# Attention over values as pairs of 64-row products in two row groups

**Trace summary.** One profiled execution on the slowest core, in us unless ns is written; L12 is line 12 of the kernel. 1 busy time (PEld: TensorE's weight loads), 2 busy tenths in 40 slices (PEclk: granted clock), 3 DMA queues, 4 the chain that ended last, 5 costly groups with the idle time before them and its releaser, 6 DMA issues.

```text
span 1871.2 us, 36854 instructions
## 1 busy us (share of the span) xinstructions
PE 1760.0 (94%) x15111; PEld 1469.9 (79%) x15111; DVE 1188.4 (64%) x2671; ACT 847.1 (45%) x1852; POOL 386.4 (21%) x276
## 2 busy tenths in 40 slices
PE   6999899899999999999999999999999975799998
PEld 6999788678778877877787788778778853599998
DVE  3444444475846766674677577476756656688887
ACT  2355453344345344434543544454344321377776
POOL 0156200040014004000400310040022004133333
PEclk9999999999999999999999999999999986799999
DMA  8058643243243324334242433233233200000000
GB/s 321 0 204 317 242 158 136 71 180 123 102 158 136 126 78 166 128 113 155 97 155 71 178 119 129 97 154 136 87 139 136 91 9 1 1 19 18 19 21 21
DMA packets 43615, 215.71 MB, mean 115 GB/s; under 512 B 4332, under 2 KB 12232, under 8 KB 22472
## 3 DMA queue, kind: packets, MB, share of 16 engines
q1 hardware_dynamic: 43136, 213.40, 30.5%
q10 hardware_dynamic: 328, 0.18, 0.0%
HBM read 188.01 MB, written 25.56 MB: 114 GB/s over the span
## 4 chain that ended last, share of the span: by engine, by line
PE 68%; DVE 12%; issue 9%; POOL 5%; ACT 4%; DMA 1%; ACTq 0%; POOLq 0%; SPq 0%; DVEq 0%
PE bank L846 25%; PE bank L912 14%; PE bank L895 6%; PE bank L785 4%; PE bank L775 4%; DVE arena L1565 4%; POOL arena L723 2%; PE bank L989 2%; PE bank L936 2%; PE bank L886 2%; PE bank L836 2%; PE bank L1014 2%; PE bank L1005 1%; PE bank L981 1%; PE bank L825 1%
## 5 line engine op out<-in xcount | busy, mean ns | idle before, releaser
L846 PE MATMUL bank<-xm_high,w_ring 128*128 128x512 f32 x1024 | 336.8, 400 | 8.6 <-DVE xm_low L1592 4.2
L1220 ACT ACTIVATE arena<-bank,col 128x512 f32<-128x512 f32 x256 | 173.9, 689 | 307.2 <-PE bank L846 307.2
L846 PEld LDWEIGHTS bank<-xm_high,w_ring 128*128 128x128 f32 x1024 | 193.5, 189 | 54.9 <-ACT arena L1220 5.4
L670 POOL TENSOR_TENSOR rstd<-spread,minus_half 128x4 f32<-128x4 f32 x24 | 24.3, 1013 | 947.9 <-DVE spread L1501 748.5
L846 PE MATMUL bank<-xm_low,w_ring 128*128 128x512 f32 x512 | 200.6, 392 | 0.0
L670 POOL TENSOR_TENSOR rstd<-ss,minus_half 128x32 f32<-128x32 f32 x32 | 172.8, 5430 | 111.2 <-DVE ss L1598 111.2
L912 PE MATMUL bank<-split,w_out 128*128 128x512 f32 x768 | 190.1, 398 | 0.0
L1565 DVE STREAM_TRANSPOSE arena<-arena 32x512 f32<-32x512 f32 x256 | 179.9, 703 | 5.0 <-PE bank L1005 0.2
L912 PEld LDWEIGHTS bank<-split,w_out 128*128 128x128 f32 x768 | 140.0, 188 | 36.1 <-issue 7.3
L846 PE MATMUL bank<-w_ring,xm_high 128*128 128x512 f32 x512 | 161.4, 396 | 0.0
L1220 ACT ACTIVATE arena<-bank 128x512 f32<-128x512 f32 x176 | 103.7, 594 | 124.7 <-PE bank L846 78.1
(11 more groups left out here) (157 smaller groups left out, 3202.5 us busy)
## 6 DMA issues: line engine op xcount, KB each, us to landing
w_ring<-w_parts SPq DMA_DIRECT2D x128, 1024.0 KB, 6.0
w_out<-w_parts SPq DMA_DIRECT2D x32, 1024.0 KB, 4.6
w_parts<-split SPq DMA_DIRECT2D x40, 512.0 KB, 3.4
arena<-in_L_cond_qkv_w SPq DMA_DIRECT2D x12, 512.0 KB, 9.5
arena<-in_x SPq DMA_DIRECT2D x4, 1024.0 KB, 9.4
out_x<-arena SPq DMA_DIRECT2D x32, 128.0 KB, 1.7
arena<-in_L_cond_out_w SPq DMA_DIRECT2D x1, 2048.0 KB, 9.9
arena<-in_L_cond_ffn_w SPq DMA_DIRECT2D x4, 512.0 KB, 7.3
```

What stands on the lines that cost most here:

```text
L670: pool.tensor_tensor(dst, src, minus_half[:, 0:n], ALU.pow).then_inc(dst_ready.sem, 1)
L846: last = mm(ps[:, :], narrow(c, n), wide(c, w), start=((c, n, w) == (0, 0, 0)), stop=((c, n, w) == last_pass))
L1220: act.activation(dst, ps[:, 0:width], func, **kw).then_inc(ring.emptied_sem["act"], 1)
```

**Starting point.**

| what | us |
|---|---|
| median of three runs (lowest to highest) | 1873.62 (1871.53 to 1874.71) |
| the profiled execution: time, span | 1872.94, 1871.2 |
| TensorE matmul busy | 1760.0 (94%) |
| TensorE weight loads busy | 1469.9 (79%) |
| VectorE busy | 1188.4 (64%) |
| ScalarE busy | 847.1 (45%) |
| attend matmuls (L895) busy, idle before | 119.6, 1.1 |

**Computes.**

```python
qkv = (x1 @ qkv_w + qkv_b).reshape(Bc, Tc, 3, H, DH)          # H = 16, DH = 128
q, k, v = (qkv[:, :, 0], qkv[:, :, 1], qkv[:, :, 2])
attn = jnp.einsum('bthd,bshd->bhts', q, k) * DH ** (-0.5)
attn = jax.nn.softmax(attn, axis=-1)
attn_out = jnp.einsum('bhts,bshd->bthd', attn, v).reshape(Bc, Tc, INNER)
attn_out = attn_out @ out_w + out_b
```

**Change tried.** Each product of 128 rows by 128 columns becomes two of 64 rows by 64 columns, rows and columns 0 to 63 and 64 to 127; the blocks off the diagonal, which are left out, are zero. The two sides go to two row groups of the array and to two banks, and a bank holds one side of two heads. The evictions and the subtractions become two per bank, each 256 columns in runs of 64, and `project_out` waits for both banks of a pair.

```diff
+PAIR = 2
+ROWS2 = P // PAIR
...
+        def of_side(h, part, side):
+            return split[:, h, part, :].rearrange("p (g n) -> p g n", g=G)[:, :, side * ROWS2:(side + 1) * ROWS2]
+        def of_head(ps, k):
+            return ps[:, k * G * ROWS2:(k + 1) * G * ROWS2].rearrange("p (g n) -> p g n", g=G)
...
             def attend(s, q):
                 pe.wait_ge(probT_ready.sem, probT_ready.at(s, q + 1))
                 ring1.wait_emptied(pe, s, "v", G * q + G - 1)
-                for h in range(QUAD):
-                    ps = begin(ring1, s, "o", QUAD * q + h)
-                    for g in range(G):
-                        last = mm(ps[:, g * P:(g + 1) * P], v_tok[:, g, h * DH1:(h + 1) * DH1], probT[:, g * QUAD + h, :], start=True, stop=True)
-                    last.then_inc(ring1.filled_sem, 1)
+                for pair in range(PAIR):
+                    banks = [begin(ring1, s, "o", QUAD * q + PAIR * pair + side) for side in range(PAIR)]
+                    for k in range(PAIR):
+                        h = PAIR * pair + k
+                        for g in range(G):
+                            for side in range(PAIR):
+                                own, at_col = slice(side * ROWS2, (side + 1) * ROWS2), (k * G + g) * ROWS2
+                                last = mm(banks[side][:, at_col:at_col + ROWS2], v_tok[own, g, h * DH1:(h + 1) * DH1], probT[own, g * QUAD + h, own], start=True, stop=True)
+                                if k == PAIR - 1 and g == G - 1:
+                                    last.then_inc(ring1.filled_sem, 1)
...
                 for h in heads:
-                    ring1.wait_emptied(pe, s, "o", QUAD * q + h)
+                    ring1.wait_emptied(pe, s, "o", QUAD * q + h // PAIR * PAIR + PAIR - 1)
...
             def outputs(s, q):
...
-                for h in range(QUAD * q, QUAD * q + QUAD):
-                    ps = ring1.wait_filled(act, s, "o", h)
-                    act.activation(split[:, h % QUAD, 0, :], ps[:, :], ACT.Identity, bias=column("qkv_b", 2 * H + h)).then_inc(o_high_ready.sem, 1)
+                for i in range(QUAD):
+                    ps = ring1.wait_filled(act, s, "o", QUAD * q + i)
+                    for k in range(PAIR):
+                        h = i // PAIR * PAIR + k
+                        act.activation(of_side(h, 0, i % PAIR), of_head(ps, k), ACT.Identity, bias=column("qkv_b", 2 * H + QUAD * q + h))\
+                           .then_inc(o_high_ready.sem, 1)
...
+            def lower_outputs(s, q, pairs):
+                for pair in pairs:
+                    for side in range(PAIR):
+                        i = QUAD * q + PAIR * pair + side
+                        dve.wait_ge(o_high_ready.sem, o_high_ready.at(s, PAIR * i + PAIR))
+                        for k in range(PAIR):
+                            h = PAIR * pair + k
+                            ins = dve.scalar_tensor_tensor(of_side(h, 1, side), of_head(ring1.bank(s, "o", i), k), column("qkv_b", 2 * H + QUAD * q + h),
+                                                           of_side(h, 0, side).bitcast(F32), ALU.add, ALU.subtract)
+                        ins.then_inc(ring1.emptied_sem["dve"], 1)
```

More of the change, by code:

```diff
@@ L139, in first_fills @@
             fills += qk(q + 1, range(QUAD))
-        fills += [("o", QUAD * q + h, "dve") for h in range(QUAD)]
+        fills += [("o", QUAD * q + i, "dve") for i in range(QUAD)]
         if q < QUADS - 1:
@@ L432, in build @@
         out_in = sem("out_in", 16 * QUADS)
-        o_high_ready, h_high_ready, h_ready2 = sem("o_high_ready", H), sem("h_high_ready", 2 * HALF), sem("h_ready2", 2 * HALF)
+        o_high_ready, h_high_ready, h_ready2 = sem("o_high_ready", PAIR * H), sem("h_high_ready", 2 * HALF), sem("h_ready2", 2 * HALF)
         f2_used, xm2_high_ready, xm2_ready = sem("f2_used", HALF), sem("xm2_high_ready", C), sem("xm2_ready", C)
@@ L1679, in lot @@
                         widen(r, q)
-                        lower_outputs(s, q, (0, 1))
+                        lower_outputs(s, q, range(1))
                         shifted(ring_of(r), r, q, 1, prob2, two)
-                        lower_outputs(s, q, (2, 3))
+                        lower_outputs(s, q, range(1, PAIR))
                         def last_turned2(q=q):
@@ L1689, in lot @@
                     else:
-                        lower_outputs(s, q, range(QUAD))
+                        lower_outputs(s, q, range(PAIR))
                 gate(s, 0, "out_b", GATE1)
```

**After the run.** Run time went up by 0.56%.

The kernel takes 1882.17 us after the change (median of seven runs, 1878.99 to 1885.84), against 1871.53 us for the kernel before, timed beside it (1869.62 to 1874.71). The ratio is 1.0056 with a 95% interval of 1.0043 to 1.0069: 8 to 13 us slower. The profiled execution has a span of 1880.3 us at a granted clock of 0.979, as before.

What follows compares the result with a forecast made beforehand. The prediction took TensorE, busy 94% of the span, as the bound. 1874 us less 55 (attend calls) plus 14 (evictions) gave about 1833, moved to 1838 us for the load price; range 1820 to 1890.

Steps and rivals of the forecast that it cites:

- That the two row groups work side by side: Attend products on TensorE: row groups run at the same time as column groups do, though no row showed row groups.
- That the call would fall from 3.73 to about 2.0 us, 55 us in all,: Attend call, 64 records with half the moving columns: 1.7 us saved times 32 calls, if row groups run side by side.
- The price of a load: Attend's weight loads: about 107 ns per 128 columns, loads doubled; side by side a call stays near 3.5 us, nothing won.
- The strongest way to the other side: Attend: loads of both row groups in turn, 6.8 us a call, 3.1 us more times 32, about 1975 us; slower 0.25.
- The cost of the evictions, 14 us: Twice the evictions at half width: 1.5 to 2 us of wait per lot in the fourth quad, over eight lots.

**Why the prediction was wrong in direction.**

It forecast 1838 us and faster; the kernel is 10.6 us slower, at 1882 us. That this lies inside the range of 1820 to 1890 us is owed to the width of the range: the gain that was forecast did not come.

The main cause is that the attend call (the products of one quad of heads, 32 calls in all) is set by its weight loads, which the change doubles, so no time was won there: 3.79 us a call against 3.73. A load of 128 weight columns takes about 110 ns whether it fills 64 rows or 128. Before, 32 of them one after the other take 3.73 us; with half the moving columns at the same loads that call still took 3.68 us. After, each of two row groups has 32 of them, at the same time. With half the weight columns the new call fell to 2.08 us, with half the moving columns it stayed at 3.76 us. With nothing won, the costs of the change are left: 0.15 us at each call, and waits for the evictions.

- **That the two row groups work side by side** was right. With all products put into one row group, records started 113 ns apart at the full clock, against 56 ns with two. The Trainium skill says the same on its page "TensorEngine Tiling (Array Packing)", under Key Properties: different tiles can load and multiply in parallel. The trace agrees, 113 against 56 ns.
- **That the call would fall from 3.73 to about 2.0 us, 55 us in all,** is the step that failed: it measured 3.79 us. It was carried over from column groups, where 32 records took 1.08 us. But a column group of 32 columns also has a quarter of the weight columns to load; a row group has all 128. Only the streaming was halved, and the loads alone already fill the call.
- **The price of a load was seen, and given too little weight.** From the load records (192 ns for 128 columns, 110 ns for 32) the prediction worked out 107 ns a load (its slope of 0.85 ns a column gives 109) and a call near 3.5 us, and then moved its sum by only 5 us for it. The measured spacing of 110 to 113 ns is that price. The Trainium skill, page "TensorE: Matmul & The Clock Gate", section "LDWEIGHTS (loading the stationary operand)", gives the columns divided by 1.2 as the time in ns, without regard to rows; by this an estimate for 128 columns is 107 ns. The trace agrees: 110 ns apart with 128 rows and half the moving columns, 113 ns with 64 rows in one row group.
- **The strongest way to the other side,** loads of the two groups one after the other at 107 ns and 1975 us, did not happen: 64 loads took 3.79 us.
- **The cost of the evictions, 14 us,** was too large. Two half evictions in place of each whole one, in the kernel before, cost 0.7 to 4.3 us. They make the transpose of the second layer in a lot's fourth quad wait 0.39 us for VectorE and add 0.5 us to a lot, not 1.5 to 2; mid-lot they are hidden, as forecast.
- **The prediction had no cost for the products themselves.** The new products with whole evictions made the kernel 4.5 to 8.2 us slower, of which about 3 us in the profiled execution were a lower clock. 0.15 us a call (4.8 us) lies at the call: its first load no longer runs under the matmuls before it, and the call is 0.06 us longer. Why the load comes late is not settled. Its idle time, 10.3 us over 31 calls, is the same after the change, with half the moving columns, with half the weight columns and with one row group, so it comes with the 64-row products and not with how long they load or stream. The Trainium skill, page "TensorEngine Tiling (Array Packing)", section Key Properties, states that changing the tiling mode drains the engine. That would fit the idle loads, but no run here changed it by itself.
- **The sum.** Between the two profiled executions, the stretch from the first attend call to the last grew by 10.8 us (1242.5 to 1253.4 us). What lies ahead of it and behind it came out 1.7 us shorter, so the spans differ by 9.1 us. A lot (16 sequences, four quads of heads) with a second layer beside it grew by about 1.2 us (167.0 to 168.2 us): 0.15 us at each of four calls, about 0.24 us at the transpose and about 0.4 us at the output projection of the fourth quad. The evictions alone made such a lot 0.5 us longer and the products alone 0.6 us. The first lot grew by 3.0 us (156.1 to 159.1 us): without a second layer in between, the values of the next quad and the output projection wait for VectorE, the latter 0.98 us. The two parts of the output projection's delay, evictions and the filling of banks in pairs, were not told apart further.

Even if the loads had been cheaper, 55 us was too much: with half the weight columns the call lost 1.7 us, 55 us in all, but the kernel came out only 37 us under the one after the change (27 us under before, one run), because TensorE then waited longer for VectorE, the second layer's scores 15.4 us in place of 4.8.

**What to carry to other kernels.**

Before a product is split over row groups, ask whether its streaming or its weight loads set the time: here a load cost by its weight columns and not by its rows (110 ns for 128 columns with 128 rows, 113 ns with 64), so splitting rows doubles the loads and two groups side by side only win that back. A quick test is a run with half the moving columns, and one with half the weight columns. The gain read from column groups did not carry over to row groups, because only column groups make each load smaller.

**What the runs showed of the hardware that was not expected.**

In the kernel before, the 16 fp32 products of a call (32 records) took 3.73 us with 128 moving columns and 3.68 us with 64, so the loads alone fill the call. The streaming alone comes close to it as well: the values of the second layer, four records with weights of the same size and 256 moving columns, start 0.87 us ahead of attend (734.89 to 735.76 us). That is about 218 ns a record, and an estimate of 109 ns for 128 columns. Loads and streaming were about balanced, and the length of the call did not tell which of them set it.

With every product of attend in one row group the granted clock fell from 1.00 to 0.50 (2.4 to 1.2 GHz) inside each of the 32 calls, between 2.1 and 6.0 us after their start, and over the span it was 0.906 in place of 0.979. With two row groups at 64 moving columns it stayed at 1.00 through the call shown and was 0.979 over the span; with 32 moving columns in two groups it was 0.960. The lower clock cost more than the loads in both, one run each. With one row group a call of 7.1 us at the full clock would be 3.3 us longer than after the change, about 106 us in all by this estimate, and the kernel took 258 us more (2140 us). With half the moving columns the call at the full clock was no longer, and the kernel took 31 us more (1913 us). What in the products brings the clock down was not tested.
